# Half-width products of two masked layers made full width, with half of their low parts made in the layer behind

### What is the reference?

```python
# x: (8, 256, 1024) float32; four residual layers, one after the other
x = x + einsum('bsi,boi->bso', x, L0_weight[ids0])                      # layer 0: a weight of its own per batch
x = x + einsum('bti,oi->bto', x, W1) + b1 + 2.0 * (x @ A1[ids1]) @ B1[ids1]   # layer 1: shared weight, low rank
x = x + einsum('bsi,oi->bso', x, W2) + b2 \
      + coeff[b] * einsum('bsi,bio->bso', x, 2 * mask - 1)              # layer 2: masked layer, a weight per batch
x = x + einsum('bsd,od->bso', x, W3) + b3 + (x @ A3[ids3]) @ B3[ids3]   # layer 3: shared weight, low rank
```

### What does the change do?

In both masked layers (`WIDE_GROUPS = (0, 1)`) the two 256-column products with a high weight become one of 512 columns, into a bank per batch. ScalarE drains the first half of a bank pair with the bias, and VectorE adds the second half. The bank rings of the masked layers become 4 pairs. The low parts of the first `LATE = 8` result tiles are not made in the masked layer but as the first thing VectorE does in layer 3; the low-rank product of the other half of the batches comes first there, and in layer 1 as well. The rings of raw weights and of W2 get one slot more each, the factors A of layer 3 are loaded and split during layer 1, and the order of some waits and loads follows.

```diff
@@ -22,7 +22,7 @@
 STACK = P // ROWS
 UNIT = KT * P
 BLOCK = HT * 2 * N
-RAW, HI, AUX = 7, 4, 2
+RAW, HI, AUX = 8, 4, 3
 OWN = QUAD * OT
 TILES = HALVES * OT
 PRODUCTS = 14
...
@@ -36,6 +36,10 @@
 FIRST_UNIT = (0, OWN, OWN + PRODUCTS, 2 * OWN + PRODUCTS)
 LORA_SCALE = {1: 2.0, 3: 1.0}
 
+WIDE_GROUPS = (0, 1)
+
+LATE = OT
+
 FIRST_UNITS = [(0, 0), (1, 0), (2, 0), (0, 1), (1, 1), (2, 1)]
 
 IN_PARTS = 2
...
@@ -146,6 +152,13 @@
     return TILES * (2 * g + layer // 2)
 
 
+def split_at(g, layer, t):
+
+    if layer == 2 and g in WIDE_GROUPS:
+        t = (t - LATE) % TILES
+    return own_tiles(g, layer) + t + 1
+
+
 def begun_index(name, m):
     return m if name == "A11" else HT * list(BEGUN).index(name) + M_AT[m]
 
...
@@ -339,12 +353,16 @@
 
             return (banks[0:4], banks[4:8]) if layer == 1 else (banks[4:8], banks[0:4])
 
-        def own_bank(t):
-            return banks[(t + 4) % 8]
-
-        def own_pair(t, h):
-
-            return bank_pairs[t % 4][:, :].rearrange("p (b h n) -> p b h n", b=PAIR, h=2)[:, :, h, :]
+        def pair_at(layer, t):
+
+            return (t + layer) % 4
+
+        def own_bank(layer, t, b):
+            return banks[2 * pair_at(layer, t) + b]
+
+        def own_pair(layer, t, h):
+
+            return bank_pairs[pair_at(layer, t)][:, :].rearrange("p (b h n) -> p b h n", b=PAIR, h=2)[:, :, h, :]
 
         @block.sync
         def _(sp):
...
@@ -523,16 +540,17 @@
                 pool.dma_start(kept_lo[layer // 2][i, :, :], lo_slot(u).bitcast(F32)).then_inc(spilled_lo[u % RAW], 16)
 
             def load_w2(g, w):
-                j, o = 1 - w // OT, w % OT
+                o = w % OT
+                n = TILES * g + w
                 if w >= AUX:
-                    pool.wait_ge(merged, OWN * g + PAIR * (w - AUX + 1))
+                    pool.wait_ge(merged, PAIR * (n - AUX + 1))
                 else:
 
                     pool.wait_ge(summed_weights, len(SUMMED) * g + SUMMED.index(("S4", 0)) + 1)
 
-                pool.dma_start(aux_slot(w % AUX)[:, 0:P], kept_diag[:, o * P:(o + 1) * P]).then_inc(
-                    w2_loaded[w % AUX], 16)
-                pool.dma_start(aux_slot(w % AUX)[:, P:UNIT], w2[o, :, :]).then_inc(w2_loaded[w % AUX], 16)
+                pool.dma_start(aux_slot(n % AUX)[:, P:UNIT], w2[o, :, :]).then_inc(w2_loaded[n % AUX], 16)
+                pool.dma_start(aux_slot(n % AUX)[:, 0:P], kept_diag[:, o * P:(o + 1) * P]).then_inc(
+                    w2_loaded[n % AUX], 16)
 
             def keep_lora_b(g):
                 for n, layer in enumerate((3, 1)):
...
@@ -651,8 +669,8 @@
             def masked_drain(g, t):
                 j, o = 1 - t // OT, t % OT
                 act_e.wait_ge(units_done, unit(g, 2, 2 * t + 1) + 1)
-                identity(val_tile(o, j), own_bank(t)[:, :],
-                         bias[:, OT + o:OT + o + 1]).then_inc(own_drained, 1)
+                identity(by_batch(val_tile(o, j)), own_pair(2, t, 0), bias[:, OT + o:OT + o + 1]).then_inc(
+                    masked_begun if g in WIDE_GROUPS else own_drained, 1)
 
             def result_hi(g, layer, t):
                 j, o = 1 - t // OT, t % OT
...
@@ -741,10 +759,11 @@
                             merged_weight(g, i)
                         if i == 2 * t + HI - 1 and t and layer == 2:
                             masked_drain(g, t - 1)
-                            result_hi(g, layer, t - 1)
+                            if g not in WIDE_GROUPS:
+                                result_hi(g, layer, t - 1)
                         if layer == 2 and i + AHEAD < OWN:
                             sign(g, i + AHEAD)
-                    if layer == 0 and t:
+                    if t and (layer == 0 or g in WIDE_GROUPS):
                         result_hi(g, layer, t - 1)
                     if layer == 0 and g == 0:
                         for o in range(OT):
...
@@ -817,6 +836,8 @@
                     if n == 2 and layer == 1:
                         sign(g, 0)
                 next_weights(g, layer, 10)
+                if layer == 1:
+                    lora_a_part(g, 3)
                 if next_group:
                     for t in range(OT, OT + HT):
                         next_hi(t)
...
@@ -941,12 +962,17 @@
                 dve.wait_ge(units_done, unit(g, 0, last_unit(g, 0, t)) + 1)
                 if g:
                     dve.wait_ge(val_loaded[t], 16)
-                tt(by_batch(val_tile(o, j)), own_pair(t, 0), by_batch(val_tile(o, j)), ALU.add).then_inc(half_drained, 1)
-
-            def drain_low(g, t):
+                tt(by_batch(val_tile(o, j)), own_pair(0, t, 0), by_batch(val_tile(o, j)), ALU.add).then_inc(half_drained, 1)
+
+            def drain_low(g, layer, t):
                 j, o = 1 - t // OT, t % OT
-                dve.wait_ge(half_drained, TILES * g + t + 1)
-                tt(by_batch(val_tile(o, j)), own_pair(t, 1), by_batch(val_tile(o, j)), ALU.add).then_inc(own_drained, 1)
+                if layer == 0:
+                    dve.wait_ge(half_drained, TILES * g + t + 1)
+                else:
+
+                    dve.wait_ge(masked_begun, TILES * WIDE_GROUPS.index(g) + t + 1)
+                tt(by_batch(val_tile(o, j)), own_pair(layer, t, 1), by_batch(val_tile(o, j)), ALU.add).then_inc(
+                    own_drained, 1)
 
             def result_lo(g, layer, t):
                 j, o = 1 - t // OT, t % OT
...
@@ -1073,11 +1099,11 @@
                         if layer == 2 and i + AHEAD < OWN:
                             merge(g, i + AHEAD)
                         if i == 2 * t + HI - 1 and t:
-                            if layer == 0:
-                                drain_low(g, t - 1)
+                            if layer == 0 or g in WIDE_GROUPS:
+                                drain_low(g, layer, t - 1)
                             else:
                                 result_lo(g, layer, t - 1)
-                    if layer == 0 and t:
+                    if t and (layer == 0 or g in WIDE_GROUPS and t > LATE):
                         result_lo(g, layer, t - 1)
                     if layer == 0 and g == 0:
                         for o in range(OT):
...
@@ -1096,7 +1122,9 @@
                                 lora_b_part(g, l)
                 if layer == 0:
                     drain(g, TILES - 1)
-                    drain_low(g, TILES - 1)
+                    drain_low(g, layer, TILES - 1)
+                elif g in WIDE_GROUPS:
+                    drain_low(g, layer, TILES - 1)
                 result_lo(g, layer, TILES - 1)
 
             def next_weights(g, layer, i):
...
@@ -1111,6 +1139,9 @@
 
             def shared(g, layer):
                 next_group = layer == 3 and g + 1 < GROUPS
+                if layer == 3 and g in WIDE_GROUPS:
+                    for t in range(LATE):
+                        result_lo(g, 2, t)
 
                 for i in range(2):
                     t_sum(g, layer, 0, i)
...
@@ -1121,10 +1152,10 @@
                     t_lo(g, layer, 0, i)
                 next_weights(g, layer, 1)
                 next_weights(g, layer, 2)
+                product_lo(g, layer, 0)
                 product_lo(g, layer, 1)
                 for i in range(2):
                     t_sum(g, layer, 2, i)
-                product_lo(g, layer, 0)
                 for i in range(2):
                     t_sum(g, layer, 3, i)
                 for i in range(2):
...
@@ -1277,16 +1310,13 @@
                 for i in range(OWN):
                     t, b = own_at(g, layer, i)
                     j, o = 1 - t // OT, t % OT
-                    ring = 8 if layer else 4
-                    if b == 0 and t >= ring:
-                        pe.wait_ge(own_drained, own_tiles(g, layer) + t - ring + 1)
-                    elif b == 0 and layer:
-
-                        pe.wait_ge(sum_done, sum_at(g, 1, (1, 2) if t < 4 else (2, 1), t % 4))
-                    elif b == 0 and g:
-
+                    if b == 0 and t >= 4:
+                        pe.wait_ge(own_drained, own_tiles(g, layer) + t - 4 + 1)
+                    elif b == 0 and (g or layer):
+
+                        before = (g, 1) if layer else (g - 1, 3)
                         for m in (0, 1):
-                            pe.wait_ge(sum_done, sum_at(g - 1, 3, (1, 2) if t < 2 else (2, 1), 2 * (t % 2) + m))
+                            pe.wait_ge(sum_done, sum_at(*before, (1, 2) if t < 2 else (2, 1), 2 * (t % 2) + m))
                     u = unit(g, layer, i)
                     if u == 0:
 
...
@@ -1313,16 +1343,20 @@
                             c = (k // HT + 1, j + 1)
                             pe.wait_ge(c_split, 4 * HT * g + HT * FINISHED.index(c) + M_AT[k % HT] + 1)
                         s = SLOTS[g, layer][k // HT + 1, j + 1]
+                        col = (k - o) % KT
+                        w = hi_slot(u)[:, col * P:(col + 1) * P]
+                        if g in WIDE_GROUPS:
```

(42 more changed lines are left out.)

### What does the profiler show before the change?

One profiled execution on the slowest core, in us unless ns is written; L12 is line 12 of the kernel. 1 busy time (PEld: TensorE's weight loads), 2 busy tenths in 40 slices (PEclk: granted clock), 3 DMA queues, 4 the chain that ended last, 5 costly groups with the idle time before them and its releaser, 6 DMA issues.

```text
span 725.6 us, 11122 instructions
## 1 busy us (share of the span) xinstructions
PE 718.8 (99%) x4301; PEld 640.2 (88%) x4301; DVE 537.0 (74%) x605; ACT 404.4 (56%) x504; POOL 109.5 (15%) x208
## 2 busy tenths in 40 slices
PE   8999999999999999999999999999999999999998
PEld 6888888888999998888888888888889999988886
DVE  6999789939899897993668787591389899657022
ACT  6665555455699887454345553433449899553210
POOL 2004021131021102141430050000001111001010
PEclk9999999999999999999999999999999999999999
DMA  9978998597689879699997699934547988754532
GB/s 329 379 270 250 360 388 333 212 353 259 231 316 327 283 234 375 227 332 404 414 397 254 198 311 399 361 118 173 203 125 269 342 304 282 260 205 175 200 131 104
DMA packets 62807, 201.11 MB, mean 277 GB/s; under 512 B 8146, under 2 KB 16082, under 8 KB 62754
## 3 DMA queue, kind: packets, MB, share of 16 engines
q1 hardware_dynamic: 43954, 132.40, 50.9%
q0 software_dynamic: 18256, 67.47, 25.8%
q10 hardware_dynamic: 544, 0.52, 0.2%
HBM read 153.70 MB, written 46.66 MB: 276 GB/s over the span
## 4 chain that ended last, share of the span: by engine, by line
PE 95%; DMA 3%; DVE 1%; SPq 0%; issue 0%; ACT 0%
PE bank_pair L1318 17%; PE bank_pair L1246 16%; PE bank_pair L1228 13%; PE bank_pair L1229 13%; PE bank_pair L1230 13%; PE bank_pair L1325 8%; PE bank_pair L1260 8%; PE bank_pair L1349 3%; DMA w_lo_f<-w_dram 3%; PE bank_pair L1356 2%; SPq L398 0%; DVE act_f L1008 0%; DVE lora_h L1050 0%; DVE aux L909 0%; DMA ids_sb<-ids_dram 0%
## 5 line engine op out<-in xcount | busy, mean ns | idle before, releaser
L882 DVE TENSOR_TENSOR w_lo<-w_lo_f,w_hi 128x1024 fp32r<-128x1024 f32 x146 | 178.0, 1221 | 43.5 <-ACT w_hi L613 43.3
L613 ACT ACTIVATE w_hi<-w_lo_f 128x1024 fp32r<-128x1024 f32 (+1 forms) x150 | 156.0, 1042 | 96.2 <-PE bank_pair L1260 39.7
L1228 PE MATMUL bank_pair<-act,w_hi 128*128 128x512 f32 x448 | 174.8, 390 | 0.0
L1229 PE MATMUL bank_pair<-act,w_hi 128*128 128x512 f32 x448 | 174.8, 390 | 0.0
L1230 PE MATMUL bank_pair<-act,w_lo 128*128 128x512 f32 x448 | 174.3, 389 | 0.0
L1318 PE MATMUL bank_pair<-act,w_hi 128*128 128x256 f32 x1024 | 133.3, 283 | 0.0
L1246 PE MATMUL bank_pair<-act,w_hi 128*128 128x512 f32 x512 | 128.6, 393 | 0.8 <-ACT w_hi L613 0.8
L1318 PEld LDWEIGHTS bank_pair<-act,w_hi 128*128 128x128 f32 x1024 | 127.5, 192 | 0.0
L610 ACT ACTIVATE val<-bank_pair,bias 128x512 f32<-128x512 f32 x96 | 64.1, 681 | 86.9 <-PE bank_pair L1230 78.5
L1246 PEld LDWEIGHTS bank_pair<-act,w_hi 128*128 128x128 f32 x512 | 91.9, 189 | 17.8 <-ACT w_hi L613 1.5
L929 DVE SCALAR_TENSOR_TENSOR w_lo_f<-w_lo_f,coeff_sb,aux 128x1024 f32<-128x1024 f32 x64 | 82.0, 1281 | 29.6 <-ACT w_lo_f L642 24.9
(11 more groups left out here) (53 smaller groups left out, 535.5 us busy)
## 6 DMA issues: line engine op xcount, KB each, us to landing
w_lo_f<-w_dram SPq DMA_DIRECT2D x90, 512.0 KB, 6.3
w_lo_f<-mask_dram SPq DMA_DIRECT2D x64, 512.0 KB, 4.7
kept_hi<-w_hi POOLq DMA_DIRECT2D x28, 512.0 KB, 6.6
kept_lo<-w_lo POOLq DMA_DIRECT2D x28, 512.0 KB, 7.8
aux<-w_dram POOLq DMA_DIRECT2D x32, 448.0 KB, 5.7
w_lo<-kept_lo SPq DMA_DIRECT2D x28, 512.0 KB, 3.8
w_hi<-kept_hi SPq DMA_DIRECT2D x28, 512.0 KB, 4.5
kept_b<-lora_b POOLq DMA_DIRECT2D x32, 256.0 KB, 9.4
```

The lines of the kernel that those rows point to most:

```text
L613: return nc.scalar.activation(dst, src, ACT.Copy, scale=scale)
L882: tt(lo_slot(u), src, hi_slot(u).bitcast(F32), ALU.subtract).then_inc(split_ready, 1)
L1228: nc.tensor.matmul(dst, lhs_hi, moving_hi, start=start, stop=False, skip_group_check=more)
L1229: nc.tensor.matmul(dst, lhs_hi, moving_lo, start=False, stop=False, skip_group_check=more)
```

### How fast was the old version?

| | before |
|---|---|
| time, median of 3 runs | 728.68 us |
| time of the profiled execution | 727.39 us |
| its span | 725.6 us |
| TensorE (PE) busy, share | 718.8 us, 99% |
| VectorE (DVE) busy, share | 537.0 us, 74% |
| ScalarE (ACT) busy, share | 404.4 us, 56% |
| granted TensorE clock | 1.0 throughout |
| subtraction of a weight unit (L882, 128x1024) | 1221 ns |
| coefficient and W2 for a unit (L929, 128x1024) | 1281 ns |
| tile drain by VectorE (L1030, 128x512 from a bank) | 685 ns |
| low part of a result tile (L955, 128x512) | 686 ns |
| HBM traffic | 276 GB/s over the span |

### Faster or slower?

The kernel now needs 0.50% less time.

The changed kernel takes 725.65 us (median of 14 runs, 724.72 to 727.20), the kernel before 729.03 us (14 runs, 727.23 to 733.79). The ratio is 0.9950, with a 95% interval of 0.9936 to 0.9965: 2.6 to 4.7 us faster, in the middle about 3.5 us. The profiled execution took 725.12 us, with a span of 723.3 us against 725.6 us.

The account below looks back on a forecast made before the run. TensorE, busy for 718.8 of 725.6 us, was taken to set the time. The sum was 728.7 - 5.6 (wide form) + 4.5 (layer 3 of group 0) = 727.6 us, with a range of 722.5 to 733.5 us.

Parts of the forecast that it names:

- The gain of the wide form: Both masked layers: a unit falls from 2.89 to 2.79 us, saving 5.6 us over 64 units, 2.8 us in each group.
- The loss in layer 3 of group 0: Start of layer 3, group 0: 8 late low parts, 5.5 us, make TensorE wait 3.6 us, 4 to 5 with later start.
- slack of 1.9 us: Layer 3, group 0: drains freeing the banks for S1 end at 306.6 us, TensorE begins S1 at 308.5 us.
- Group 1 loses nothing: Layer 3, group 1: VectorE is busy for only 22.2 of 31.1 us, so nothing is lost there.
- The step on the lag: Second half of the masked layer: VectorE becomes full and starts layer 3 about 1 to 2 us later.
- The step on the rings: Whole kernel: the larger rings remove no wait that TensorE has now; no gain was counted.
- The strongest way to the other side: Masked layers: ScalarE and VectorE, waiting for each other in every drain, fall behind 3 us per group, about 734 us.
- a change within 0.5%: Whole kernel: time within 0.5% of before, chance 0.48; faster by over 0.5% had 0.31, slower by over 0.5% had 0.21.

### Why was the prediction right, and what it missed?

The main cause of the measured gain of 3.4 us (729.03 to 725.65) is the 512-column form: it takes 2.77 us from each of the two masked layers (92.16 to 89.39 us of TensorE's time), 5.5 us in all. VectorE's late low parts give 4.0 us of it back in layer 3 of group 0 (87.48 to 91.50 us). The rest, 1.5 to 2 us, comes from outside the wide form: with both masked layers put back to the half-width form the kernel still took 727.27 us, 0.9979 of before (0.9962 to 0.9995). The kernel before with one more slot in the ring of raw weights, and the smaller memory for DMA descriptors that makes room for it, gained as much (726.90 us, 0.9972 of before).

**The gain of the wide form: right.** The forecast read 2.89 us for a unit of weights with 16 half-width and 8 low products and 2.79 us for the wide kind, and made 5.6 us of it over 64 units. It measured 5.54 us by the layers, and with one layer wide 2.6 us in timed runs (727.27 to 724.64). No streamed column is saved: 16 x 256 are 8 x 512. The 16 half-width products took 1.92 us, 120 ns each, and the 8 wide ones 1.84 us, 230 ns each, so a pair made one saves 10 ns and a unit 0.08 us (0.087 by the whole layer). The 256 columns more cost 110 ns, near one column a cycle at the granted clock of 1.0, which is 2.4 GHz; counted so, the columns alone are 107 and 213 ns, and 13 and 17 ns are left over. What these are is not shown; there are half as many of them. The Trainium skill, "TensorE: Matmul & The Clock Gate", section "Back-to-back issue gap", puts the spacing of a lone warm product at N / 2.4 + 2.5 ns, 109 and 216 ns here; by it the gain would have been 8 x 2.5 = 20 ns a unit, an estimate of 1.3 us in all. The trace does not agree: 120 and 230 ns. The same section gives a sustained 131 ns for a 512-column product in a stream of weight loads and products, which is the case here, and this is not reached either: 230 ns.

**The loss in layer 3 of group 0: right in place and cause, a little too large.** The forecast said that 5.5 us of low parts ahead of everything meet a slack of 1.9 us and, with VectorE coming 1 to 2 us later, cost 4 to 5 us there, and nothing in group 1. It measured 4.0 us and 0.0 us. With those low parts cut to 8 of 256 columns, which leaves out a part of the computation, TensorE's waits vanished and the kernel took 721.63 us, 4.0 us less. The term that was too large is 8 x 0.69 = 5.5 us: the low parts follow each other every 0.60 us and take 4.8 us. Group 1 loses nothing, as forecast: its split weights are read back from memory, so VectorE has less to do and still waits 2.2 and 1.4 us for low-rank results there.

**The step on the lag was wrong.** The forecast let VectorE be full in the masked layer and so start layer 3 some 1 to 2 us later. It was nearly full, 43.96 of 44.70 us, but not behind: it came to the last low part 0.7 us later than before, and that is one new drain. Its sums in layer 3 start 7.73 us after TensorE's entry against 2.20 us before (280.49 - 278.29), 5.53 us later, of which the 8 low parts are 4.8 us and this drain, with which VectorE and ScalarE wait for each other once more, the other 0.7. The first wait was not where the forecast looked either. It took its slack of 1.9 us from the drains of finished sums, in front of the first products with a sum of blocks; TensorE was first held earlier in the layer, for 1.9 us, by the low-rank result. By the timelines it would have been some 2.4 us more, had the change not moved both low-rank results ahead of two sums of VectorE (an estimate; no run has the old order with the late low parts).

**The step on the rings was wrong, and is the larger part of why 727.6 us was 1.9 us too high.** The forecast said that the larger rings remove no wait that TensorE has now, and left the rest of the change at zero. The profile of before had such a wait, 0.79 us in layer 1 of group 0, which took 88.54 us there and 87.47 us with the change: VectorE sat for 1.13 us on a load, its low-rank result came late, and TensorE stood still. The load was asked for at 98.01 us, when the DMA engines were full (a share of 1.03 and 416 GB/s from 100 to 113.5 us), and landed 16.1 us later. The kernel before with one more raw slot asked for it at 96.66 us and had it at 103.70, 10.9 us before its use; it took 726.90 us, 0.9972 of before (0.9959 to 0.9986). That this wait explains the whole of the 1.5 to 2 us is not shown: it is 1.07 us of layer 1 in the one profile there is, the profile with the slot lost 1.8 us in layer 0 and was no shorter, and the longest runs of before, up to 733.79 us, were not profiled. What the new order adds is open: without the larger rings and the wide form the kernel took 727.62 us, 0.9971 to 1.0007 of before. Neither the third slot for W2 nor the smaller descriptor memory was tried by itself.

**The strongest way to the other side did not come.** It had ScalarE and VectorE fall behind by 3 us in each masked layer, for 734 us. Even with all 16 low parts made inside the layer the two masked layers took 89.99 and 89.39 us. That kernel took 724.27 us, 1.4 us less than the changed one: the part of the change that was to spare VectorE in the masked layer costs more than it spares. In group 0 the 8 low parts cost TensorE 0.6 us inside the masked layer and 1.85 us more at the start of the next.

The forecast gave the most chance to a change within 0.5%. The ratio of 0.9950 (0.9936 to 0.9965) lies on that border, so which side came true is not decided. The sum with what was measured: -5.5 (wide form) + 4.0 (late low parts) - 1.5 to 2.0 (rings, and the order if it does anything) = -3.0 to -3.5 us.

### What carries over to other kernels?

Merging two half-width products that share a weight into one full-width product saved 10 ns a pair here (2 x 120 against 230 ns) with the same count of columns; on an engine that is 99% busy nearly all of it reached the end (2.6 of 2.77 us in group 1), where the second drain found room. Before work is moved from one stage to the next, compare the slack where it leaves with the slack where it lands: here a stage that was 98% full kept TensorE fed all the same, and the start of the next, with 1.9 us of slack, did not. And before a larger ring is put at nothing, look for the load with the smallest lead in the stretch where DMA is full: here one slot moved a load from landing as it was needed to 10.9 us ahead, and the kernel before gained 0.28% with it (0.14 to 0.41%).

### What was not expected of the hardware?

A 512-column fp32r product with its weight load has a spacing of 230 ns in a long series, and a 256-column one 120 ns, at the same granted clock. In the three-product series of the shared layers the wide one takes 0.23 us too. A load of 512 KB took 16.1 us to land where DMA was full (a share of 1.03), and 7.0 us where one more slot let it be asked for ahead of four others (one load in each of two profiles). A subtraction of two 8-column pieces on 128 partitions took VectorE about 86 ns ((1.38 - 0.69) / 8), so an operation left almost empty is a cheap way, in a trial whose result is not used, to take a cost away and leave the order as it is.
